# Values of two later attentions projected early and reloaded in 64-byte pieces; most of each following layer norm moved ahead

## The chip, the cores and the metric

The kernel runs on one core of one Trainium2 chip. The metric is the device time of one execution in microseconds, lower is better. The figure for the kernel before is the median of three runs.

## What is computed

A chain of eight residual layers on `x`, 2048 tokens of 256 numbers (8 batches of 256 tokens). Three are cross attentions to one and the same context of 8 x 256 rows of 192 numbers: 16 heads of 16 numbers, `L0x` (masked), `L2x` and `L3x`. What matters here:

```python
q = heads(layernorm(x) @ Wq)          # 16 heads of 16
k = heads(context @ Wk)
v = heads(context @ Wv)               # context is the same in all layers
out = softmax(q @ k.T * scale) @ v
x = x + out @ Wo + bo
# each attention is followed by a layer norm and a routed layer:
x = x + moe(layernorm(x))             # L0f: 8 experts, one per token; L2f: top 2; L3f: top 4 of 16
```

The values of `L2x` and `L3x` depend on the context and on weights alone, not on `x`.

## The kernel before

**Blocks.** The program is a row of blocks. In each block every engine has its own written-out list of instructions, and semaphores (`wait_ge`, `then_inc`) order the lists against each other. All engines meet at the end of a block.

**An attention (`xattn_phase`)** goes through 8 batches `b` of 256 tokens, each in 8 steps `k` of two heads. In a step TensorE (PE) scores the heads `2k, 2k+1` of batch `b+1` (L841) and the transposed scores of the same heads of batch `b` (L849). VectorE (DVE) takes the maximum of the first (L1103), ScalarE (ACT) the exponential of the second (L1022). There are two score banks, so PE waits for DVE's maximum of the head before last. Behind each pair of heads PE has one or two other pieces: queries at `k=1`, keys at 3, turned maxima (L879) at 0 and 4, values at 5 (L835), the turned-back output at 5 (L911), the output projection at 6 (L919), `weigh` (probabilities times values, L890) at 0, 2, 4 and 7. ACT's list at `k=4..6` is: copy the turned maxima (L1009), issue two small transfers of them (L1015), copy an output (L1029), two exponentials, copy the values out of the accumulator into `va` (L1003), copy the turned-back output (L1034), two exponentials. PE's output projection waits for L1034. Ahead of batch 0 there is a pass that only scores batch 0; in it PE waits at `k=2` for the loads of `wv`, `wo` and `bo`, then projects the values of batch 0.

`va` holds, for 2 batches, 2 key tiles and 16 heads, a slot of 32 numbers per head: 16 values, then ones (set by GpSimd, POOL, at L753), whose product gives the sum of the probabilities.

**Transfers.** SyncE (SP) issues per batch 6 transfers for the queries (`stack_queries`) and 6 for the keys (`stack_keys`), each of 128 pieces of 1 KB. One list, in order.

**L3x** overlaps with the end of the experts of L2f: its first two batches share DVE, POOL and the transfers with the gathering of expert rows (L1555, L1567).

**After each attention** comes `norm_phase` in a block of its own: statistics joined, a power on POOL, 16 tiles normalised on DVE (L262), turned by PE (L326), copied by ACT (L343), and router logits (L308) after every four tiles. PE opens the block with three matmuls on ones, `keep_busy` (L142).

**The first router (`softmax_router`)** then has a block in which DVE counts and places tokens. PE has one piece in it, two counting products (L1276, L1277). In the next block POOL scatters 16 tiles of rows to DRAM (L1744), ACT loads the first tile (L1676) once all are sent, PE turns it (L1609), and the experts run.

Of the kernel before, what the change touches and what calls it, by code (L numbers as in the profile page):

```python
# [66 lines left out]
first_made x_joined rows_summed sh_h_done sh_h_put sh_y_done sh_y_added""".split()  # L67
DMA_SIGNALS = """loaded weights_in even_expert_in odd_expert_in shifted_in stored shared_in
rows_sent scratch_zeroed even_part_in odd_part_in tile_stored quarter0_back quarter1_back quarter2_back
quarter3_back last_back output_weights_in local_weights_in affine_in keys_sent queries_sent rows_set key_weights_in query_weights_in mask_in first_context_in context_in first_x_in x_in ident_in first_keys_in second_keys_in third_keys_in even_queries_in odd_queries_in lower_max_in  # L70
upper_max_in lower_max_sent upper_max_sent router_in tile_in""".split()
# [147 lines left out]
def norm_phase(c, transposed=True, fetch=None, router=None, divide=None, turned_room=None, late=None):  # L219
# [10 lines left out]
    groups = BACK_GROUPS if late else NORM_GROUPS  # L230
# [3 lines left out]
    with ctx:  # L234
# [43 lines left out]
        def _(pool):  # L278
# [11 lines left out]
            if divide:  # L290
                pool.wait_ge(*normed(NT))
                divide.rest(pool)
# [6 lines left out]
        if transposed:  # L299
            @block.tensor  # L300
            def _(pe):
# [49 lines left out]
    for sgn, n in ((variance, len(groups)), (powered, len(groups)), (normed, NT)):  # L351
        sgn.spent(n)
# [142 lines left out]

def xattn_phase(c, tag, masked=False, scale=0.25, biased=False, scale_in=False, room=None):
# [29 lines left out]
    K_LOADS = 6 + 2 * masked  # L526
    with ctx:  # L527
# [24 lines left out]
        n_loads, n_query_loads, SCALES = 2 + biased, 1 + 2 * scale_in, 1 + scale_in  # L552
# [55 lines left out]
        def turn_rows(pe, b):  # L608
# [3 lines left out]
            if ahead and b < 2:  # L612
                pe.wait_ge(*k_rest(b + 2))
            elif b < 3:
# [10 lines left out]
        def project_keys(pe, b):  # L625
# [4 lines left out]
            if b == 2 and not ahead:  # L630
                pe.wait_ge(*v_put(1))
                if masked:
                    pe.wait_ge(*ctx_in[1](16))
# [106 lines left out]
        wv, wo = (sb(n, [P, KD, D]) for n in ("wv", "wo"))  # L740
# [8 lines left out]
        def _(pool):  # L749
# [31 lines left out]
            pool.wait_ge(*powered(len(GROUPS)))  # L781
# [5 lines left out]
        def _(sp):  # L787
            if not ahead:
# [4 lines left out]
            sp.dma_start(wv[:], dram[tag + "wv"]).then_inc(loaded.sem, 16)  # L793
# [32 lines left out]
        def _(pe):  # L826
# [119 lines left out]
            for k in range(STEPS):  # L946
                step(-1, k)
                if k == 2:
                    pe.wait_ge(*loaded(16 * n_loads))
                    project_values(0)  # L950
# [8 lines left out]
            for b in range(B):  # L959
                for k in range(STEPS):  # L960
# [20 lines left out]
                    elif k == 5:  # L981
                        if b + 1 < B:
# [16 lines left out]
        def _(act):  # L999
# [49 lines left out]
            put_values(0)  # L1049
# [5 lines left out]
            for b in range(B):  # L1055
                for k in range(STEPS):
# [20 lines left out]
                    elif k == 5 and b + 1 < B:  # L1077
# [11 lines left out]
        def _(dve):  # L1089
# [35 lines left out]
            def measure(b):  # L1125
                dve.wait_ge(*y_added(b + 1))
                for t in range(2):
                    tile_stats(c, 2 * b + t)
# [17 lines left out]
            for b in range(B):  # L1146
                for k in range(STEPS):
# [16 lines left out]
                    elif k == 7 and b:  # L1164
                        measure(b - 1)
                    if ahead and b < 2 and k in (2, 4, 6, 7):
                        t = LEAD_TILES + 4 * b + (2, 4, 6, 7).index(k)
                        measured = late.combine(dve, t)
                        if k == 7:
                            find_moments(dve, 3 + b, measured)  # L1170
            normalise_out(B - 1, 0)
            normalise_out(B - 1, 1)
            add(B - 1)
# [7 lines left out]
    for sgn in (variance, powered):  # L1181
        sgn.spent(len(GROUPS))
# [13 lines left out]
    for par in range(2):  # L1196
        q_in[par].spent(16 * 6 * (B // 2))
        max_in[par].spent(32 * B)
    for sgn, n in ((k_proj, 1), (k_put, 1), (k_rest, 1), (q_proj, 1), (q_put, 1), (q_rest, 1),
                   (normed, 1), (turned, 1), (x_put, 1), (v_proj, 1), (v_put, 1), (scored, HEADS),  # L1200
# [17 lines left out]
def softmax_router(c, tag, top, weights, slots, rows_back, firsts, prefetch, passed=None, shared=None):  # L1218
# [11 lines left out]
    with ctx:  # L1230
# [23 lines left out]
        def fetch(sp):  # L1254
# [10 lines left out]
            shared.spare[0:E, 8:16].rearrange("p a d -> p (a d)") if shared else None))  # L1265
# [3 lines left out]
        def _(pe):  # L1269
# [9 lines left out]
            if shared:  # L1279
                shared.fall(pe, 0)  # L1280

        @block.scalar
        def _(act):
# [3 lines left out]
            if shared:  # L1287
                shared.activate(act, 0)

# [180 lines left out]
def expert_phases(c, tag, room=None, nxt=None, routes=None):  # L1470
# [16 lines left out]
    with ctx:  # L1487
# [6 lines left out]
        b2 = c.sb("ex_b2", [P, 2, D], ctx=ctx)  # L1494
# [1666 lines left out]
```

## Time and profile before

| | us |
|---|---|
| median of three runs | 2425.33 (2424.93 to 2425.37) |
| the profiled execution, device time | 2422.08 |
| its span, first to last instruction | 2419.4 |
| PE busy in the span | 2185.0 |
| DVE busy | 1234.2 |
| ACT busy | 1060.2 |

The profiled execution is 3.3 us below the median, and 2.7 us of it lie outside the span. A row of the timeline gives the start in us from the beginning of the span, the duration of the merged group, engine, line, operation, output and inputs, the count, and in brackets how long the engine had been idle and what ended that. `PEld` is PE's loading of weights, which starts with the matmuls it is for. `SPq`, `ACTq` and `PEq` are the queues' own instructions, such as the issue of a transfer. PE's clock is given as the share of full speed that was granted: 1.00 is 2.4 GHz, 0.50 is 1.2 GHz.

### The profile page before, as it was taken

To read this page: it belongs to the slowest core of one execution; us is meant where nothing else is said; L and a number is where in the kernel's file an instruction comes from. 1 tells how busy PE (TensorE), PEld (TensorE's weight loads), DVE (VectorE), ACT (ScalarE), POOL (GpSimd) and SP (SyncE) were. 2 spreads that over 40 slices of the span, in tenths; PEclk is the share of its full clock that TensorE was granted. 3 is DMA by queue.
4 is the path that set the end of the run, shared out by engine and by line. 5 is a ranking of instruction groups with operands and counts; after the bars stand their busy time and mean duration, and the time that the engine had idled before them with its cause. 6 is when DMAs were issued, how large, how long until landed. Compare 5 with 4: busy or idle time off the path is not lost. (4 is left out here: it accounts for less than half of the span.)

```text
span 2419.4 us, 42215 instructions
## 1 busy us (share of the span) xinstructions
PE 2185.0 (90%) x13432; PEld 1623.6 (67%) x13433; DVE 1234.2 (51%) x3049; ACT 1060.2 (44%) x2619; POOL 526.7 (22%) x570
## 2 busy tenths in 40 slices
PE   8997499679897999898999998999999799889998
PEld 5664398444565874466886664679999466568887
DVE  5664200479886239886335764100000477477874
ACT  2663133314586333486523663124444156554332
POOL 2000200430122530123541000220000520065443
PEclk9999699799999999999999999999999799999999
DMA  6451142200000000000005421023331643100001
GB/s 166 146 174 73 63 161 106 66 18 0 27 0 22 22 18 0 27 1 16 1 17 97 80 42 77 35 87 113 109 109 37 140 87 76 22 20 27 20 27 35
DMA packets 95235, 142.72 MB, mean 59 GB/s; under 512 B 14368, under 2 KB 81792, under 8 KB 90112
## 3 DMA queue, kind: packets, MB, share of 16 engines
q1 hardware_dynamic: 79456, 118.79, 17.4%
q0 software_dynamic: 4608, 12.59, 1.8%
q10 hardware_dynamic: 11040, 9.67, 1.4%
q8 instruction: 73, 1.20, 0.2%
q14 instruction: 58, 0.48, 0.1%
HBM read 76.29 MB, written 26.21 MB: 42 GB/s over the span
## 5 line engine op out<-in xcount | busy, mean ns | idle before, releaser
L1103 DVE TENSOR_REDUCE xa_mx<-ps 128x2 f32<-128x512 f32 x384 | 247.1, 686 | 71.2 <-PE ps L841 69.1
L1022 ACT ACTIVATE xn_tok<-ps 128x512 f32<-128x512 f32 x384 | 211.1, 605 | 50.7 <-PE ps L849 47.9
L2379 PE MATMUL ps<-lo_w,lp_hs 128*128 128x512 f32 x384 | 174.3, 605 | 4.5 <-ACT lp_hs L2426 2.8
L841 PE MATMUL ps<-xa_ks,xa_qs 48*128 48x256 f32 (+1 forms) x768 | 157.4, 320 | 19.6 <-DVE xa_mx L1103 9.7
L142 PE MATMUL ps<-ones 128*128 128x384 f32 (+1 forms) x400 | 147.0, 492 | 29.0 <-PEq L527 5.7
L841 PEld LDWEIGHTS ps<-xa_ks,xa_qs 48*128 48x128 f32 (+1 forms) x768 | 105.4, 190 | 92.9 <-DVE xa_mx L1103 57.7
L1668 ACT ACTIVATE xn_T<-ps,ex_b 128x128 f32<-128x128 f32 x296 | 108.7, 367 | 132.8 <-PE ps L1620 112.6
L849 PE MATMUL ps<-xa_qs,xa_ks 49*128 49x256 f32 (+1 forms) x768 | 152.6, 318 | 4.5 <-ACT xn_tok L1022 4.5
L1700 DVE TENSOR_TENSOR room<-ps,ex_b 128x256 f32 x37 | 15.7, 425 | 257.2 <-PE ps L1627 250.3
L1620 PEld LDWEIGHTS ps<-xn_T,ex_w 128*128 128x128 f32 x1184 | 139.6, 194 | 4.5 <-issue 2.6
L1620 PE MATMUL ps<-xn_T,ex_w 128*128 128x128 f32 x1184 | 139.9, 277 | 2.4 <-issue 2.4
L2040 POOL TENSOR_TENSOR ge_hl<-ge_h,ge_hh 128x256 fp32r<-128x256 f32 x128 | 105.5, 845 | 139.1 <-ACT ge_hh L2020 139.0
L1627 PE MATMUL ps<-ex_w,xn_T 128*128 128x256 f32 x592 | 133.9, 379 | 0.0
L2379 PEld LDWEIGHTS ps<-lo_w,lp_hs 128*128 128x128 f32 x384 | 71.4, 192 | 88.1 <-issue 85.1
L142 PEld LDWEIGHTS ps<-ones 128*128 128x128 f32 x400 | 80.9, 225 | 64.8 <-issue 42.9
L1627 PEld LDWEIGHTS ps<-ex_w,xn_T 128*128 128x128 f32 x592 | 109.6, 190 | 13.4
L2635 ACT ACTIVATE lw_p<-xn_T,lw_nm 128x128 f32<-128x128 f32 (+1 forms) x256 | 113.7, 457 | 0.1
L849 PEld LDWEIGHTS ps<-xa_qs,xa_ks 49*128 49x128 f32 (+1 forms) x768 | 102.7, 188 | 12.9 <-ACT xn_tok L1022 7.6
L890 PE MATMUL ps<-xn_tok,xa_v 128*32 128x256 f32 x1536 | 105.3, 392 | 1.8 <-ACT xa_ot L1029 1.7
L2684 DVE CUSTOM_DVE_ANT_0 xn_T<-ps,la_mask 128x128 f32<-128x128 f32 (+1 forms) x256 | 75.8, 352 | 34.0 <-PE ps L2561 34.0
L2003 ACT ACTIVATE ge_gate<-ps 128x512 f32<-128x512 f32 x64 | 38.3, 599 | 119.3 <-PE ps L1968 119.3
L2077 DVE SCALAR_TENSOR_TENSOR x_res<-ps,gr_cw,x_res 128x256 f32<-128x256 f32 x208 | 86.0, 476 | 0.9 <-PE ps L1985 0.9
(390 smaller groups left out, 4973.6 us busy)
## 6 DMA issues: line engine op xcount, KB each, us to landing
xa_ks<-xa_khl SPq DMA_DIRECT2D x144, 128.0 KB
xa_qs<-xa_qhl SPq DMA_DIRECT2D x135, 128.0 KB, 3.7
ex_w<-in_L0f_w_dram SPq DMA_DIRECT2D x16, 1024.0 KB, 7.1
ex_w<-in_L2f_w_dram SPq DMA_DIRECT2D x16, 1024.0 KB, 6.9
ex_stage<-rows_in ACTq DMA_DIRECT2D x60, 128.0 KB, 2.1
ge_w<-in_L3f_w_dram SPq DMA_DIRECT2D x16, 384.0 KB, 3.0
rows_in<-zero SPq DMA_DIRECT2D x8, 640.0 KB, 3.9
rows_out<-zero SPq DMA_DIRECT2D x8, 640.0 KB, 5.3
```

The source lines that it names most:

```text
L142: self.nc.tensor.matmul(self.ps[:, bank, 0:wide * P], self.ones[:], self.ones[:].unsqueeze(1).to_broadcast([P, wide, P]), start=True, stop ...
L841: ins = nc.tensor.matmul(c.ps[:, M_BANK + h % 2, qt * S:(qt + 1) * S], qs[r:r + ROWS_M, b % Q_BUFS, n, qt * P:(qt + 1) * P], ks[r:r + ROWS ...
L849: ins = nc.tensor.matmul(c.ps[:, S_BANK + (HEADS * b + n) % 3, kt * S:(kt + 1) * S], ks[r:r + ROWS_S, b % K_BUFS, h // 2, kt * P:(kt + 1) ...
L890: ins = nc.tensor.matmul(c.ps[j * SLOT:(j + 1) * SLOT, O_BANK, 0:S], va[:, b % 2, kt, h], pT[:, h % SLOTS, kt], start=(kt == 0), stop=(kt ...
L1022: nc.scalar.activation(pT[:, h % SLOTS].rearrange("p k q -> p (k q)"), c.ps[:, S_BANK + (HEADS * b + n) % 3], ACT.Exp).then_inc(exped.sem, 1)
L1103: nc.vector.tensor_reduce(mx[:, half, :, col], c.ps[:, M_BANK + h % 2].rearrange("p (t n) -> p t n", t=2), AX_X, ALU.max).then_inc(max_put ...
L1620: ins = nc.tensor.matmul(c.ps[:, f % 4, 0:P], w1[:, buf, k, f * P:(f + 1) * P], xT[:, k], start=(k == 0), stop=(k == KD - 1))
L1627: ins = nc.tensor.matmul(c.ps[:, Y_BANK, 0:D], h[:, f], w2[:, buf, f], start=(f == 0), stop=(f == FC - 1))
L1668: nc.scalar.activation(h[:, f], c.ps[:, f % 4, 0:P], ACT.Relu if first else ACT.Silu, bias=0.0 if first else b1[:, buf, f:f + 1]).then_inc ...
L2040: nc.gpsimd.tensor_tensor(hl[:, g % 2, cols], h[:, g % 2, cols], hh[:, g % 2, cols].bitcast(F32), ALU.subtract).then_inc(h_rest.sem, 1)
L2379: ins = nc.tensor.matmul(c.ps[:, 3 * tt + n, :], hs[:, k, tt * P:(tt + 1) * P], wqkv[:, k, n * INNER:(n + 1) * INNER], start=(k == 0), sto ...
L2635: ins = nc.scalar.activation(pr[:, h % AHEAD, lo:hi], sc[:, h % AHEAD, lo:hi], ACT.Exp, bias=nm[:, h, n:n + 1], scale=-1.0, accum_out=rs[: ...
```

## The change

Three things.

1. `EarlyValues`: the weights of the values of L2x and L3x are loaded during the first norm, and all 16 groups (8 batches of two layers) are projected by PE in the first router's block (6 groups, behind the counting products) and in the scatter's block (10 groups, before the first tile is turned). ACT copies each group to `kept`; SP stores them to DRAM in two transfers of 2 MB, ahead of the experts.
2. L2x and L3x no longer project or copy values. `load_values(b)` brings them back with two transfers per batch, whose pieces are 64 bytes, one head's 16 numbers, into the slots of `va`. PE's `weigh` waits for them.
3. At the end of every attention DVE and POOL find the statistics of the first 14 tiles and normalise them (`normalise_early`, `put_early`), before the last batch is added; the norm block handles the last two tiles only, and its three opening `keep_busy` matmuls go.

```diff
+EARLY = NT - 2
-def norm_phase(c, transposed=True, fetch=None, router=None, divide=None, turned_room=None, late=None):
+def norm_phase(c, transposed=True, fetch=None, router=None, divide=None, turned_room=None, late=None, done=0):
-    groups = BACK_GROUPS if late else NORM_GROUPS
+    groups = BACK_GROUPS if late else ((done, NT),) if done else NORM_GROUPS
-                c.keep_busy(3 if router else 1, 5)
+                if not done:
+                    c.keep_busy(3 if router else 1, 5)
-                    pe.wait_ge(*normed(t + 1))
+                    if t >= done:
+                        pe.wait_ge(*normed(t - done + 1))
...
+class EarlyValues:
+    ROUTER_SHARE = 6
+    def fetch(self, sp):
+        for n, tag in enumerate(EARLY_VALUES):
+            sp.dma_start(self.wv[:, n], self.c.dram[tag + "wv"]).then_inc(self.w_in.sem, 16)
+    def project(self, pe, lo, hi):
+        c = self.c
+        pe.wait_ge(*self.w_in(32))
+        for n in range(lo, hi):
+            pe.wait_ge(*self.put(n - 3))
+            for kt in range(2):
+                at = n % B * S + kt * P
+                for k in range(KD):
+                    ins = c.nc.tensor.matmul(c.ps[:, n % 4, kt * D:(kt + 1) * D], c.ctxT[:, k, at:at + P],
+                                             self.wv[:, n // B, k], start=(k == 0), stop=(k == KD - 1))
+            ins.then_inc(self.made.sem, 1)
+    def keep(self, act, lo, hi):
+        for n in range(lo, hi):
+            act.wait_ge(*self.made(n + 1))
+            self.c.nc.scalar.copy(self.kept[:, n].rearrange("p k d -> p (k d)"), self.c.ps[:, n % 4]
+                                  ).then_inc(self.put.sem, 1)
+    def store(self, sp):
+        for n in range(2):
+            sp.wait_ge(*self.put(B * (n + 1)))
+            sp.dma_start(self.c.dram["early_values"][n], self.kept[:, B * n:B * n + B].rearrange("p b k d -> p (b k) d")
+                         ).then_inc(self.stored.sem, 16)
...
+            def load_values(b):
+                sp.wait_ge(*weighed(CH * (b - 1)))
+                for k in range(2):
+                    sp.dma_start(va[:, b % 2, k, :, 0:HD],
+                                 dram["early_values"][EARLY_VALUES.index(tag), :, 2 * b + k].rearrange(
+                                     "p (h d) -> p h d", h=HEADS)).then_inc(v_in[b % 2].sem, 16)
...
-            sp.dma_start(wv[:], dram[tag + "wv"]).then_inc(loaded.sem, 16)
+                sp.dma_start(wv[:], dram[tag + "wv"]).then_inc(loaded.sem, 16)
+            else:
+                sp.wait_ge(*mstep(2))
+                load_values(0)
...
                 if b + 2 < B:
                     stack_queries(sp, b + 2)
+                if not masked and b + 1 < B:
+                    load_values(b + 1)
                 if b + 3 < B:
                     stack_keys(sp, b + 3)
...
-                    pe.wait_ge(*v_put(b + 1))
+                    pe.wait_ge(*(v_put(b + 1) if masked else v_in[b % 2](32 * (b // 2 + 1))))
...
-                        if b + 1 < B:
+                        if masked and b + 1 < B:
                             project_values(b + 1)
...
+            def put_early():
+                dve.wait_ge(*powered(len(GROUPS) + 1))
+                dve.wait_ge(*weighed(CH * B))
+                for t in range(EARLY):
+                    nc.vector.tensor_scalar(c.xn[:, t], c.x[:, t], mean[:, t:t + 1], rstd[:, t:t + 1],
+                                            ALU.subtract, ALU.mult)
...
+            normalise_early(measured)
             normalise_out(B - 1, 0)
             normalise_out(B - 1, 1)
+            put_early()
             add(B - 1)
             measure(B - 1)
...
+            if values:
+                values.project(pe, 0, values.ROUTER_SHARE)
...
             sp.wait_ge(*zeroed(32 * B))
+            if values:
+                values.store(sp)
...
+            if values:
+                values.project(pe, values.ROUTER_SHARE, 2 * B)
             turn(0)
+            if values:
+                pe.wait_ge(*values.put(2 * B))
```

## Rows read from the trace of the kernel before

**Rows 1.** The page: busy us and share of the span by engine.

```profile
PE 2185.0 (90%) x13432; PEld 1623.6 (67%) x13433; DVE 1234.2 (51%) x3049; ACT 1060.2 (44%) x2619; POOL 526.7 (22%) x570
```

**Rows 2.** Timeline of L2x, all engines, steps 4 to 6 of one batch.

```profile
1336.53 1.20 ACTq L1015 DMA_DIRECT2D xa_qs<-xa_mxT  x2
...
1337.23 1.99 PE L835 MATMUL ps<-xa_wv,ctx_T 128*128 128x256 f32 x8
...
1338.04 1.09 ACT L1022 ACTIVATE xn_tok<-ps 128x512 f32<-128x512 f32 x2
...
1339.27 0.59 ACT L1003 COPY xa_v<-ps 128x512 f32<-128x512 f32 x1
...
1339.75 0.59 ACT L1034 COPY xa_onT<-ps 128x512 f32<-128x512 f32 x1
...
1340.39 1.59 PEld L919 LDWEIGHTS ps<-xa_wo,xa_onT 128*128 128x128 f32 x8 [0.26 <-ACT xa_onT L1034]
```

**Rows 3.** Timeline of L2x, PE alone: the values one batch later.

```profile
1358.47 1.99 PE L835 MATMUL ps<-xa_wv,ctx_T 128*128 128x256 f32 x8
```

**Rows 4.** Timeline of L2x: DVE in the opening pass and in batch 0.

```profile
1296.51 3.97 DVE L1103 TENSOR_REDUCE xa_mx<-ps 128x2 f32<-128x512 f32 x6 [1.08 <-PE ps L841]
```

```profile
1319.97 2.58 DVE L1103 TENSOR_REDUCE xa_mx<-ps 128x2 f32<-128x512 f32 x4 [1.02 <-PE ps L841]
```

**Rows 5.** Timeline of L3x's opening pass.

```profile
1918.45 1.81 POOL L753 MEMSET xa_v<- 128x2048 f32 x1
...
1918.85 0.43 SPq L801 DMA_DIRECT2D xa_wo<-in_L3x_wo_dram  x1
...
1924.59 3.78 PE L835 MATMUL ps<-xa_wv,ctx_T 128*128 128x256 f32 x8 [1.29 <-DMA xa_wo<-in_L3x_wo_dram]
```

**Rows 6.** Timeline: end of L0x and the norm behind it.

```profile
217.53 0.69 DVE L1123 TENSOR_TENSOR x_res<-x_res,ps 128x512 f32<-128x512 f32 x1 [4.82 <-PE ps L919]
...
219.39 3.21 PE L142 MATMUL ps<-ones 128*128 128x384 f32 x6 [1.90 <-PEq L527]
...
222.39 0.63 PE L326 MATMUL ps<-eye,xn_tok 128*128 128x128 f32 x2
...
223.24 0.63 PE L326 MATMUL ps<-eye,xn_tok 128*128 128x128 f32 x2
...
223.78 3.97 DVE L262 TENSOR_SCALAR xn_tok<-x_res,ln_mo_mean,ln_rstd 128x256 f32<-128x256 f32 x12 [0.85 <-POOL ln_rstd L287]
...
225.29 1.88 PE L308 MATMUL ps<-xn_T,ro_wr 128*8 128x512 f32 x4
```

**Rows 7.** Timeline: the first router and the scatter.

```profile
243.96 0.63 PE L1277 MATMUL ps<-ro_hot,ones 128*128 128x128 f32 x2
...
251.75 0.17 DVE L1368 CAST slots<-ro_place 128x16 uint32<-128x16 f32 x1
...
253.30 1.23 POOL L1744 DMA_INDIRECT rows_in<-xn_tok,slots  x1 [29.56 <-POOLq L1230]
...
273.37 0.96 POOL L1744 DMA_INDIRECT rows_in<-xn_tok,slots  x1 [0.30 <-issue]
...
277.82 0.69 PE L1609 MATMUL ps<-eye,ex_stage 128*128 128x128 f32 x2 [33.23 <-DMA ex_stage<-rows_in]
```

**Rows 8.** Busy us by stretch (PE, PEld, DVE, ACT, POOL), PE clock, DMA share, GB/s.

```profile
280.00:285.00 5.00, 4.97 (x23) 4.98 (x24) 0.00 (x0) 1.39 (x5) 0.00 (x0) 0.50 0.03 8
285.00:290.00 5.00, 5.00 (x31) 4.59 (x31) 0.00 (x0) 1.20 (x4) 0.00 (x0) 0.98 0.09 26
```

**Rows 9.** Transfers of four stretches: 219 to 222.9, 1340 to 1440, 301.1 to 302, the end.

```profile
q1 hardware_dynamic: 439, 0.08, 11.7%
```

```profile
q1 hardware_dynamic: 6222, 5.66, 31.9%
```

```profile
ex_stage<-rows_in ACTq DMA_DIRECT2D x1, 128.0 KB, 5.3
```

```profile
out_dram<-x_res SPq DMA_DIRECT2D x1, 2048.0 KB, 7.5
```

More of the change, by code:

```diff
@@ L350, in norm_phase @@
     stepped.spent(count[0])
-    for sgn, n in ((variance, len(groups)), (powered, len(groups)), (normed, NT)):
+    for sgn, n in ((variance, len(groups)), (powered, len(groups)), (normed, NT - done)):
         sgn.spent(n)
@@ L613, in turn_rows @@
                 pe.wait_ge(*k_rest(b + 2))
+            elif not masked:
+                pe.wait_ge(*k_rest(b + 1))
+                if b == 2:
+                    pe.wait_ge(*q_rest(2))
             elif b < 3:
@@ L629, in project_keys @@
                 pe.wait_ge(*q_rest(b))
-            if b == 2 and not ahead:
+            if b == 2 and masked:
                 pe.wait_ge(*v_put(1))
-                if masked:
-                    pe.wait_ge(*ctx_in[1](16))
+                pe.wait_ge(*ctx_in[1](16))
             for ch in range(KD):
@@ L1076, in _ @@
                         put_o(b, 1)
-                    elif k == 5 and b + 1 < B:
+                    elif k == 5 and masked and b + 1 < B:
                         put_values(b + 1)
@@ L1215, in rank_rule, with softmax_router @@
     step.link(dve, nc.vector.tensor_reduce(rank, gt, AX_X, ALU.add))
-def softmax_router(c, tag, top, weights, slots, rows_back, firsts, prefetch, passed=None, shared=None):
+def softmax_router(c, tag, top, weights, slots, rows_back, firsts, prefetch, passed=None, shared=None,
+                   values=None):
     nc, ctx = c.nc, ExitStack()
@@ L1288, in _ @@
                 shared.activate(act, 0)
+            if values:
+                values.keep(act, 0, values.ROUTER_SHARE)
         @block.vector
@@ L1494, in expert_phases @@
         b2 = c.sb("ex_b2", [P, 2, D], ctx=ctx)
+        values = EarlyValues(c, ctx) if first else None
         shared = None if first else SharedExpert(c, ctx, w1[:, 0], w2[:, 0], b1[:, 0], room)
@@ L1510, in prefetch @@
         def prefetch(sp):
+            if first:
+                values.fetch(sp)
             load(sp, 0, held(0))
@@ L1513, in prefetch @@
                 load(sp, 1, held(1))
-        softmax_router(c, tag, top, weights, slots, rows_back, firsts, prefetch, passed, shared)
+        softmax_router(c, tag, top, weights, slots, rows_back, firsts, prefetch, passed, shared, values)
         rows = c.sb("ex_rows", [P, tiles, D], ctx=ctx) if first else room
@@ L1596, in _ @@
             for_spare_tiles(sp, [(out_stored, 16)])
+            if values:
+                values.finish(sp)
             if ahead:
@@ L1634, in _ @@
                     shared.fall(pe, g)
+            if values:
+                values.project(pe, values.ROUTER_SHARE, 2 * B)
             turn(0)
+            if values:
+                pe.wait_ge(*values.put(2 * B))
             if shared:
@@ L1674, in _ @@
                     shared.activate(act, g)
+            if values:
+                values.keep(act, values.ROUTER_SHARE, 2 * B)
             act.wait_ge(*sent(16 * top * NT))
@@ L1761, in expert_phases @@
     put.spent(tiles + 1)
+    if values:
+        values.spent()
     if shared:
@@ L1922, in grouped_layer @@
         divide = Divide()
[L1923 removed]
+        norm_phase(c, fetch=fetch, router=(q.wr[:], E3, LG_BANK), divide=divide, done=EARLY)
         block = ctx.enter_context(nc.Block(no_gpsimd_drain=True))
```

67 lines of the change are left out of this document (47 added, 20 removed).

## The prediction

> **What bounds the kernel now.** I read the page first. PE is busy 90% of the span, the next engine half of it [rows 1], so at first sight every matmul taken out is time won. That share is an average, so I went on to the timelines of the stages that the change touches: a whole batch of L2x on all engines, the starts of L2x and L3x, the ends of the three attentions with the norms behind them, the first router and the scatter. Last came the transfers of short stretches, for the price of small packets.
>
> In the middle of an attention a batch lasts from 1337.23 to 1358.47, 21.2 us, and PE is busy almost all of it [rows 2, 3]. The values take 1.84 us of it (the row's 1.99 us less 0.15 us in which the last matmul's end overlaps with the next piece). But the reader should look at what PE waits for right after: the output projection at 1340.39 (its weight load in the row) waited for ACT's copy L1034. ACT is tightly packed there: two issues of transfers until 1337.73, an output copy, two exponentials from 1338.04, the values' copy at 1339.27, L1034 at 1339.75 [rows 2]. So PE and ACT both set the pace at this place.
>
> In the first router the bound is DVE's chain, which ends at 251.92; in the scatter it is POOL's row of 16 issues from 253.30 to 273.37 and two round trips, until PE turns the first tile at 277.82 [rows 7]. PE stands idle in both.
>
> **The change part by part.**
>
> *Full batches of the attentions.* PE loses 1.84 us. ACT loses one copy: its two exponentials end at 1338.04 + 0.97 = 1339.01, so L1034 can start there and not at 1339.75, 0.7 us earlier. PE would be ready before that: from 1337.23 it has 0.5 us of turning and 1.3 us of scores. So the output projection comes 0.7 us earlier, and all behind it. What is late next is ACT, and behind it DVE's maxima. There are four such batches in L2x (b = 1 to 4) and three in L3x (b = 2 to 4): 7 x 0.7 = 4.9 us. In the lighter ones (b = 5, 6, in both) the copy follows the exponentials without a gap, so only its own pace counts, 1339.75 - 1339.27 = 0.48 us: 4 x 0.48 = 1.9 us. Bounds for both: 0 and 1.84 us per batch. I take ACT's figure, since the row names ACT as what PE waited for. Batches 0 and 1 of L3x are filled by DVE, which also combines expert rows there: 0.
>
> *Start and batch 0 of L2x.* DVE stood idle for 1.08 and 1.02 us behind PE's value projections [rows 4]; these idles go: 2.1 us.
>
> *Start of L3x.* SP now waits for POOL's filling of `va` (1920.26) before it issues anything; then come two value loads, `bo`, `wo`. `wo` is issued some 3.3 us later than at 1918.85 and has 4096 small packets ahead of it. PE waits for it at k = 2. At 17 ns a packet (below) the packets take 4.2 us on 16 engines, of which 1.9 us pass before `wo` is issued. `wo` took 5.7 us to land (1918.85 to 1924.55, where PE's wait of 1.29 us ended) and would land at 1922.2 + 5.7 + 2.3 = 1930.2. Before, the next scores could begin at 1928.3, since the projection took 3.7 us at PE's lower clock [rows 5]. Cost 2 us. Bounds: -3.7 us (nothing waits, the projection is gone) and +19 us (the packets at 82 ns).
>
> *The value loads.* 16 loads of 2048 packets per attention, 4096 packets a batch. The trace has no row of many 64-byte packets. In the stretch before the first expert weights arrive, 439 packets of 60 to 512 bytes took 11.7% of 16 engines over 3.9 us, 7.3 us in all, so 16.6 ns each. In the attention 6222 packets, nearly all of 1 KB, took 31.9% of 100 us x 16, 82 ns each [rows 9]. At 16.6 ns the loads of a batch take 4.2 us, the key and query transfers (12 x 128 packets at 82 ns) 7.9 us: 12.1 us of 20.5, all hidden, with a batch of slack. At 82 ns they take 21 us, in sum 29 us, and bind. I take 16.6 ns, as these packets are the nearest in size. SP has two issues more per batch, about 1 us, of a queue that is idle for 12 of 21 us. Queued behind them are the keys, which are wanted more than a batch later.
>
> The Trainium skill speaks against the loads: DMA: Bandwidth & Descriptors, Specifications, says that below 512 B the engine does read-modify-write and misses line rate. It is one of the rivals. The trace so far leans the other way by the 16.6 ns, but no stretch of it queues thousands of such packets.
>
> *The three norms.* PE opened the block at 219.39 with 3.2 us of `keep_busy`; the logits of the first four tiles began at 225.29, 5.9 us later. Now PE turns at once. At the lower clock a tile with its filler takes 223.24 - 222.39 = 0.85 us, so four tiles and the fifth's turn take 3.8 us: logits 2.1 us earlier, behind which the block is PE's own work [rows 6]. Three norms, same pattern: 6.3 us. Bounds: 0 (the router weights come only now, or the clock rises later without the filler) and 3 x 3.0 = 9 us (the whole first turn's shift). The 14 tiles normalised ahead take 14 x 0.33 = 4.6 us on DVE (3.97 us for 12), from 212.71 to 217.4. They are hidden by PE's last output projection, for whose result DVE stood idle from 212.71 to 217.53 [rows 6]. The cover is exact: whatever quickens that projection shows the rest.
>
> *Projection in the router.* PE's counts end at 243.96 + 0.63 = 244.6 [rows 7]. Then come 6 groups, 1.84 us each at full clock and 3.7 us at half clock [rows 2, 5]. PE comes from idleness; when the experts started from idleness the clock was 0.50 for about 5 us [rows 8]. PE starts again with its counts, just before 243.96, so by about 248 it is at 2.4 GHz: one group at half clock, five at full, end near 257.4, ACT's copy 258.0. The block now ends there and not at 251.92: +6.1 us. POOL's scatter stands behind the block's end, so all of it is on the path. Bounds: 3.7 us (full clock at once: 11.0 us of projection and 0.6 of copy against DVE's 7.3) and 15 us (half clock throughout).
>
> *Projection in the scatter.* Ten groups, 18.4 us, against 24.5 us from block start to the first turned tile: hidden. *The stores.* Two of 2 MB, 7.5 us each by the final store [rows 9]. The first lies under POOL's issues. The second starts near 279, as the last scatter leaves; then the last landing and the load of the first tile share the engines with it. Such a load took 5.3 us behind 2 MB of weights [rows 9]. It takes 2.0 us otherwise. I take 2.5 us, bounds 0 and 2 x 3.3 = 6.6.
>
> **Sum.** -4.9 - 1.9 - 2.1 + 2.0 - 6.3 + 6.1 + 2.5 = -4.6 us. The profiled execution, 2422.1 us, would take 2417.5; against the median of 2425.3, which is 3.3 us above it, 2420.7.
>
> **The rivals.**
>
> *PE alone bounds.* Each of the 12 batches b = 1 to 6 then gives 1.84 us, 22.1 us in place of 6.8: 2405 us. For it: PE's share of 90%. Against it: PE's wait on L1034 and ACT's packed list [rows 2].
>
> *The projections run at half clock.* 6 x 3.7 = 22 us in the router (+15), 37 us in the scatter against 24.5 (+12), so 19 us more than assumed: 2440 us, slower. It decides from about 10 us, that is from three groups more at half clock on the path. For it: both blocks find PE at 0.50. Against it: dense work brought it to 0.98 within 5 us [rows 8].
>
> *The small packets bind.* By the rule above, each costs as much as one of 1 KB: 29 us a batch against 20.5, for 14 batches 119 us: 2540 us. It starts to cost at (20.5 - 7.9) x 16 / 4096 = 49 ns a packet. For it: three fifths of the 1 KB packets' price is enough. Against: 16.6 ns.
>
> *Half clock in the attentions.* PE gets about 1 us more idle per batch at steps 5 and 6. If that brings a spell of 3 us at half clock in every second batch, 1.5 us each, some 7 of them, +10 us: 2431 us. It decides from three spells. Nothing in [rows 2] speaks for it but the idle time itself.
>
> **How the numbers follow.** The forecast's case has 0.42 (its own range 2414 to 2428), PE alone 0.20, half clock in the projections 0.12, small packets 0.08, half clock in the attentions 0.18. The difference that a measurement of this kernel can tell from no change is about 0.2%, 4.9 us. The forecast sits just at that bound, so its case is shared between faster and same. Faster: 0.22 + 0.20 = 0.42. Same: 0.18 and 0.13 of the spells' case, 0.31. Slower: 0.27. The range of 8 in 10 leaves out the packets' case and the far ends of the half clock and of PE alone: 2405 to 2437.
>
> **What would show it.** L1034 starts right behind two exponentials, and PE waits about 1 us for it; a batch of L2x lasts 20.5 us. The first scatter begins 6 us later against the counting products, and PE's clock is 0.50 only for its first group. The load of the first tile takes 4 to 5 us. The logits begin 3.8 us after each norm block. The value loads' packets take 15 to 25 ns. The forecast is wrong if ACT's list in a batch packs otherwise, if the scatter isn't what follows the router, or if `weigh` waits for its values.

## The result and the profile after

The changed kernel took 2435.2 us (median of 6 runs, 2430.3 to 2439.8), the kernel before 2425.4 beside it (6 runs, 2420.5 to 2429.2). The ratio is 1.0046, with a 95% interval of 1.0029 to 1.0062: slower by 0.46%. A second measurement, with the experiments, gave 1.0037 (1.0023 to 1.0052). The prediction had 2421 us and leant to faster; its wide range, up to 2437, still holds the result.

The profiled execution of the changed kernel was the slowest of its six (2439.78 us), that of the kernel before took 2422.08, so the traces differ by 17.7 us where the medians differ by 9.8. Stages are compared below by their starts in the traces; a cost is believed where several kernels' traces repeat it.

The page of the changed kernel, engines and small packets, answers to [rows 1]:

```profile
PE 2209.2 (91%) x13414; PEld 1640.7 (67%) x13415; DVE 1234.4 (51%) x3049; ACT 1060.6 (44%) x2619; POOL 525.6 (22%) x570
...
DMA packets 161571, 151.11 MB, mean 62 GB/s; under 512 B 80448, under 2 KB 147872, under 8 KB 156192
```

PE has nearly the same number of matmuls, since the projections only moved, and yet 24 us more of busy time. That extra time is the first sign: many of the same matmuls were slower.

A full batch in the middle of L2x, from one copy of the turned-back output to the next (timeline), answers to [rows 2, 3]:

```profile
1376.82 0.61 ACT L1112 COPY xa_onT<-ps 128x512 f32<-128x512 f32 x1
...
1396.36 1.09 ACT L1100 ACTIVATE xn_tok<-ps 128x512 f32<-128x512 f32 x2
...
1397.32 0.61 ACT L1112 COPY xa_onT<-ps 128x512 f32<-128x512 f32 x1
...
1397.98 0.51 PEld L996 LDWEIGHTS ps<-xa_wo,xa_onT 128*128 128x128 f32 x3 [0.58 <-ACT xa_onT L1112]
```

The copy (L1034 before, L1112 now) starts right behind two exponentials, and the batch lasts 20.50 us instead of 21.24: here the forecast holds. But the first such copy comes 83.4 us after the start of L2x (SP's load of `wk`) and not 77.5. The stretches of L2x's start show why (columns as in [rows 8]), first the changed kernel, then the kernel before at the same work:

```profile
1299.00:1304.00 5.00, 4.18 (x19) 1.86 (x17) 3.28 (x6) 0.00 (x0) 3.08 (x3) 1.00 1.07 141
1305.00:1314.00 9.00, 8.84 (x26) 5.40 (x25) 4.26 (x8) 0.70 (x2) 1.26 (x1) 0.50 0.00 1
...
1332.00:1341.00 9.00, 9.00 (x64) 5.08 (x62) 3.47 (x6) 4.63 (x11) 0.65 (x1) 0.50 0.79 101
...
1360.00:1400.00 40.00, 37.39 (x334) 24.73 (x326) 28.19 (x55) 24.96 (x54) 2.53 (x2) 1.00 0.70 83
```

```profile
1290.00:1295.00 5.00, 4.90 (x22) 2.66 (x21) 3.43 (x6) 0.00 (x0) 2.92 (x3) 1.00 1.05 136
1296.00:1305.00 9.00, 8.58 (x43) 5.29 (x42) 7.47 (x13) 1.84 (x4) 1.27 (x1) 1.00 0.00 1
...
1323.00:1332.00 9.00, 8.71 (x84) 5.73 (x83) 5.52 (x11) 6.47 (x15) 0.00 (x0) 1.00 0.08 20
```

In the opening pass the scores wait for DVE's maxima. Between most of them stands a short filler (matmuls on ones, L142 in both kernels); at `k=2` the value projection had filled that wait, and now nothing does. PE was busy 4.90 us of 5 before, and 4.18 after. In the next 9 us the clock is at 0.50 (1.2 GHz), and PE gets through 26 matmuls instead of 43. It happens again at 1332. In the middle of L2x the clock stays at 1.00.

The Trainium skill, TensorE: Matmul & The Clock Gate, "A second HAM failure mode: psum-queue depth-cycling", tells of a kernel in which frequent short idles between groups of matmuls made the clock swing between its two levels. With that the trace agrees in part: none of PE's waits in L2x's scores for DVE was over 0.9 us, but in the 5 us shown ahead of the first fall there was a single one, of 0.86 us.

L3x's opening pass (timeline), answers to [rows 5]:

```profile
1933.45 1.81 POOL L815 MEMSET xa_v<- 128x2048 f32 x1
...
1938.62 0.43 SPq L876 DMA_DIRECT2D xa_wo<-in_L3x_wo_dram  x1
...
1944.68 0.80 PE L918 MATMUL ps<-xa_ks,xa_qs 48*128 48x256 f32 x4 [5.95 <-DMA xa_wo<-in_L3x_wo_dram]
```

PE still waits for the output weights, which are issued 5.2 us after the filling of `va` begins and not 0.4 us. It waits 5.95 us, where 1.29 us were left to wait before.

The end of L0x and the norm (timeline), answers to [rows 6]:

```profile
215.05 4.60 DVE L1223 TENSOR_SCALAR xn_tok<-x_res,xa_mo_mean,xa_rstd 128x256 f32<-128x256 f32 x14
...
220.34 0.69 DVE L1202 TENSOR_TENSOR x_res<-x_res,ps 128x512 f32<-128x512 f32 x1 [0.69 <-PE ps L996]
...
222.20 0.66 PE L331 MATMUL ps<-eye,xn_tok 128*128 128x128 f32 x2 [1.90 <-PEq L585]
...
226.14 1.88 PE L311 MATMUL ps<-xn_T,ro_wr 128*8 128x512 f32 x4
```

DVE's 4.60 us end at 219.65, just before the last result; the logits begin 3.9 us after the block opens and not 5.9.

The router and the scatter (timeline), answers to [rows 7]:

```profile
244.36 0.63 PE L1377 MATMUL ps<-ro_hot,ones 128*128 128x128 f32 x2
244.79 13.06 PE L527 MATMUL ps<-ev_w,ctx_T 128*128 128x256 f32 x48
...
257.89 0.58 ACT L534 COPY ev_v<-ps 128x512 f32<-128x512 f32 x1 [1.14 <-PE ps L527]
...
259.61 1.23 POOL L1861 DMA_INDIRECT rows_in<-xn_tok,slots  x1 [35.66 <-POOLq L1330]
...
279.68 0.96 POOL L1861 DMA_INDIRECT rows_in<-xn_tok,slots  x1 [0.30 <-issue]
284.74 0.41 ACTq L1793 DMA_DIRECT2D ex_stage<-rows_in  x1
286.82 0.69 PE L1720 MATMUL ps<-eye,ex_stage 128*128 128x128 f32 x2 [10.33 <-DMA ex_stage<-rows_in]
```

From the counts to the first scatter it is 15.25 us, before 9.34: +5.9. From the last scatter's issue to the load of the first tile it is 5.06 us; the kernel before took 2.42. That is the second store of 2 MB, issued at 277.13. From the load's issue to PE's turn it is still 2.1 us.

How much longer each stage lasts than in the trace before, in us; in brackets the summed length of the stretches at half clock that begin in that stage. One of 6.8 us that begins 0.8 to 1.1 us ahead of L2x is left out there: all traces of the table have it but that of the filler. The column "L0f" is norm, router, scatter and experts; "L2f" likewise; "L3x" begins with the load of its key weights, 36 to 39 us ahead of its block. The second column has the time of the profiled execution and, in brackets, the kernel's median.

| trace | us | L0x | L0f | L2x | L2f | L3x | L3f |
|---|---|---|---|---|---|---|---|
| before | 2422.1 (2425.4) | 0 | 0 | 0 (14) | 0 | 0 (41) | 0 |
| the change | 2439.8 (2435.2) | +2.8 | +6.2 | +6.6 (41) | -2.7 | +6.6 (72) | -1.0 |
| the change again | 2442.1 (2431.3) | +1.7 | +6.2 | +6.6 (41) | -2.8 | +10.0 (75) | -0.9 |
| norms alone | 2416.4 (2413.7) | +2.8 | -3.4 | -1.2 (3) | -2.2 | +0.8 (44) | -0.9 |
| no value loads | 2431.0 (2435.9) | +0.2 | +4.2 | +6.6 (41) | -2.8 | +3.1 (61) | -1.0 |
| filler | 2412.7 (2426.9) | +0.7 | +4.2 | -5.1 (3) | -6.0 | 0.0 (34) | -2.6 |
| half the filler | 2420.9 (2420.6) | +0.3 | +4.2 | -4.4 (7) | -6.1 | +7.2 (65) | -1.0 |
| last combination | 2406.1 (2409.0) | +1.0 | -2.3 | -4.9 (3) | -6.1 | -1.5 (51) | -1.0 |

L0x is almost the same code in all, so its column shows how much a stage moves by chance. L1x and L1f, the stages between L0f and L2x, stay within 1 us everywhere. The filler's trace is 14 us under its median, so its row says the least; half the filler's, which was taken at its median, repeats it in L2x. L2f is 3.3 us shorter still in the kernels with filler: 1.7 us of it lie ahead of the first scatter, since the norm no longer opens in a stretch at half clock that began in L2x, the rest in a fall of 3.4 us in its experts that isn't there.

### The profile page after: what moved, and what is told of

The parts are those of the page before. It is cut to its first block and busy times, and to the rows that moved or that the text cites. A ratio compares the mean times of both kernels' runs of the same rounds, so it can differ in the third digit from the quotient of the medians.

```text
span 2438.0 us, 42165 instructions
## 1 busy us (share of the span) xinstructions
PE 2209.2 (91%) x13414; PEld 1640.7 (67%) x13415; DVE 1234.4 (51%) x3049; ACT 1060.6 (44%) x2619; POOL 525.6 (22%) x570
## 3 DMA queue, kind: packets, MB, share of 16 engines
q1 hardware_dynamic: 145792, 127.18, 20.2%
## 5 line engine op out<-in xcount | busy, mean ns | idle before, releaser
L918 PE MATMUL ps<-xa_ks,xa_qs 48*128 48x256 f32 (+1 forms) x768 | 165.3, 334 | 34.7 <-DVE xa_mx L1182 11.0
L918 PEld LDWEIGHTS ps<-xa_ks,xa_qs 48*128 48x128 f32 (+1 forms) x768 | 110.4, 200 | 112.7 <-DVE xa_mx L1182 66.1
L142 PE MATMUL ps<-ones 128*128 128x384 f32 (+1 forms) x382 | 142.6, 498 | 23.6 <-PEq L149 4.8
L926 PE MATMUL ps<-xa_qs,xa_ks 49*128 49x256 f32 (+1 forms) x768 | 159.2, 326 | 4.5 <-ACT xn_tok L1100 4.5
L142 PEld LDWEIGHTS ps<-ones 128*128 128x128 f32 x382 | 79.4, 232 | 56.0 <-issue 35.6
L1815 DVE COPY ex_rows<-ps 128x256 f32 x19 | 8.1, 424 | 154.8 <-PE ps L1738 147.9
```

Source lines behind the costliest of these rows:

```text
L142: self.nc.tensor.matmul(self.ps[:, bank, 0:wide * P], self.ones[:], self.ones[:].unsqueeze(1).to_broadcast([P, wide, P]), start=True, stop ...
L918: ins = nc.tensor.matmul(c.ps[:, M_BANK + h % 2, qt * S:(qt + 1) * S], qs[r:r + ROWS_M, b % Q_BUFS, n, qt * P:(qt + 1) * P], ks[r:r + ROWS ...
L926: ins = nc.tensor.matmul(c.ps[:, S_BANK + (HEADS * b + n) % 3, kt * S:(kt + 1) * S], ks[r:r + ROWS_S, b % K_BUFS, h // 2, kt * P:(kt + 1) ...
```

## The experiments

They were timed in three groups, each on another chip, against the kernel before on the same chip, with 5 to 12 executions of each kernel. Ratios are to the kernel before, and kernels of different groups are compared by their ratios alone.

**The norms alone.** The kernel before with `normalise_early`, `put_early` and `done=EARLY`.

> The kernel before with the early normalisation alone: 14 tiles normalised at the end of each attention, the norm block's filler dropped; the values are projected in the attentions as before. The prediction's term says -6.3 us (bounds 0 and -9), 2419 us beside 2425.3. If this part is worth less because DVE's 14 operations come out from under the last output projection, or because the norm block without its filler stays longer at half clock, it is between 2421 and 2425 and the logits come less than 2 us earlier.

Measured 2413.7 us, ratio 0.9965 (0.9953 to 0.9978): by the ratio 8.5 us faster. The forecast's -6.3 is inside the interval. This part of the change does what it was costed at; that it does more isn't shown.

**The values alone.** The change without the early norm.

```diff
-            normalise_early(measured)
             normalise_out(B - 1, 0)
             normalise_out(B - 1, 1)
-            put_early()
             add(B - 1)
...
-        norm_phase(c, fetch=fetch, router=(q.wr[:], E3, LG_BANK), divide=divide, done=EARLY)
+        norm_phase(c, fetch=fetch, router=(q.wr[:], E3, LG_BANK), divide=divide)
```

> The change without the early normalisation: values projected early and loaded in 64-byte pieces. If the norms give their 6.3 us independently of the rest, this is 6 us above the changed kernel: 2441 us, so the early values alone cost 16 us where the prediction had them at +1.7. If the norms' gain was eaten by the rest (half clock that falls elsewhere), it is near 2435.

Measured 2442.7 us, ratio 1.0083 (1.0070 to 1.0096): 20.2 us slower. The two parts about add up: +0.83% and -0.35% make +0.48%, where the change had +0.46% and +0.37%. So the early values cost about 18 us more than the +1.7 that the prediction gave them.

**Filler where the projections stood.**

```diff
+            def fill_step(b):
+                if b:
+                    pe.wait_ge(*k_rest(min(b + 3, B)))
+                pe.wait_ge(*q_rest(min(b + 2, B)))
+                for kt in range(2):
+                    at = b * S + kt * P
+                    for k in range(KD):
+                        nc.tensor.matmul(c.ps[:, W_BANK, kt * D:(kt + 1) * D], c.ctxT[:, k, at:at + P],
+                                         wo[:, k], start=(k == 0), stop=(k == KD - 1))
...
+                    else:
+                        fill_step(0)
...
+                        elif b + 1 < B:
+                            fill_step(b + 1)
```

> The change, with eight matmuls of the old projection's size (context by output weights, result never read) put back on PE at the places in L2x and L3x where the value projections stood; ACT copies nothing. Theory of the clock (the removed matmuls leave PE waiting, and the granted clock falls to half in the first batches): the windows at 0.50 near the start of L2x (10 + 10 + 4 us in the changed kernel) go away, L2x is back to the 210 us of the kernel before or some us less, and the whole is about 2427, 8 us below the change. Rival (the 64-byte transfers hold up what PE waits for, or contend with it): PE has more to do and the transfers are the same, so the time is that of the change or up to 20 us more, 2435 to 2455.

Measured 2426.9 us, ratio 1.0013 (1.0003 to 1.0023). More work for PE made the kernel 6 to 8 us faster. L2x has 3 us at half clock instead of 41 and is 11.7 us shorter. The start of L2x in its trace:

```profile
1295.00:1300.00 5.00, 5.00 (x24) 2.94 (x22) 3.34 (x6) 0.00 (x0) 0.27 (x1) 1.00 0.42 57
1301.00:1310.00 9.00, 8.57 (x48) 5.65 (x48) 7.87 (x14) 2.85 (x6) 1.27 (x1) 1.00 0.23 54
```

The text of the expectation says eight matmuls: they are four of the program, which the profile records as eight.

**No value loads.** The values stay out of L2x and L3x: the buffer keeps its filling, `weigh` waits for none, and the results are wrong. Only the time is of use.

```diff
             def load_values(b):
-                sp.wait_ge(*weighed(CH * (b - 1)))
-                for k in range(2):
-                    sp.dma_start(va[:, b % 2, k, :, 0:HD],
-                                 dram["early_values"][EARLY_VALUES.index(tag), :, 2 * b + k].rearrange(
-                                     "p (h d) -> p h d", h=HEADS)).then_inc(v_in[b % 2].sem, 16)
+                pass
...
-                    pe.wait_ge(*(v_put(b + 1) if masked else v_in[b % 2](32 * (b // 2 + 1))))
+                    if masked:
+                        pe.wait_ge(*v_put(b + 1))
```

> The change without the loads of the values in L2x and L3x: the values stay at what the buffer was filled with, projections and stores remain. Theory of the clock: L2x keeps its spells at half clock and its time; only the start of L3x wins back the 1.4 us by which the output weights came late, and part of its 6 us wait at half clock: 2431 to 2435. Rival (transfers): L2x falls to the forecast's, about 12 us less than in the change, and the whole to 2420 to 2424.

Measured 2435.9 us, ratio 1.0054 (1.0041 to 1.0067): no gain at all. The same stretches of L2x in this kernel:

```profile
1294.00:1299.00 5.00, 4.04 (x19) 1.95 (x18) 3.54 (x6) 0.00 (x0) 2.80 (x3) 1.00 1.03 134
1300.00:1309.00 9.00, 8.84 (x25) 5.31 (x24) 3.99 (x8) 0.95 (x2) 1.26 (x1) 0.50 0.00 1
```

The clock falls at the same place without any of the 64-byte packets. This and the filler together settle it for L2x: the projections' absence costs the time, not the transfers' presence.

**Three groups in the router, thirteen in the scatter** (`ROUTER_SHARE = 3`).

> The change with three of the sixteen projection groups in the router and thirteen in the scatter, in place of six and ten. Theory (the router's groups stand on the path, the scatter's do not): in the changed kernel PE's counts end at 244.8 and its half clock at 250, where 1.4 groups are done; the other 1.6 take 2.8 us, the copy 0.6, so the block ends at 253.4 in place of 258.5, 5.1 us earlier; thirteen groups at 1.73 us end 22.5 us after the scatter's block starts, before the first tile's load is due at 24.5. The time is 5 us below the change, ratio to before about 1.0025. Rival (the scatter's projections bind too): the first tile is turned as late as in the change, and the time is that of the change, 1.0046.

Measured 2428.6 us, ratio 1.0021 (1.0007 to 1.0035). In its trace the first scatter follows the counts by 9.35 us, as before the change, so three groups hide behind DVE's chain:

```profile
242.22 0.63 PE L1377 MATMUL ps<-ro_hot,ones 128*128 128x128 f32 x2
...
251.57 1.23 POOL L1861 DMA_INDIRECT rows_in<-xn_tok,slots  x1 [29.56 <-POOLq L1330]
```

L1x starts 0.6 us later than before the change, where the change had +9.0. Of these 8.4 us, 6.5 lie in L0f and the rest in L0x, which this edit doesn't touch. More than the 5.1 us came out in L0f, since the second store now started as the last scatter had landed, and from the last scatter's issue to the load's it was 2.42 us again. By the times, the interval overlaps that of the change.

**The stores later.**

```diff
-            if values:
-                values.store(sp)
             experts(sp, store, load_next, (0, E // 2 - 1))
+            if values:
+                values.store(sp)
             experts(sp, store, None, (E // 2 - 1, E // 2))
```

> The change with the two stores of 2 MB moved on SP's queue from the scatter to behind the first fifteen sixteenths of the expert loop of L0f. Theory: in the changed kernel the last scatter's landing took 5.06 us from its issue to the next load's issue, where it took 2.42 us before, since the second store ran beside it; this goes, 2.6 us below the change, ratio 1.0035. Rival (the landing is late for another reason): the last scatter still takes 5 us, no difference; or the stores collide with the expert rows' stores at their new place, 2 us worse than the change.

Measured 2435.4 us, ratio 1.0050 (1.0037 to 1.0064): no gain. At the old place it did what was expected, 2.42 us again from the last scatter to the load:

```profile
276.23 0.96 POOL L1861 DMA_INDIRECT rows_in<-xn_tok,slots  x1 [0.30 <-issue]
278.65 0.41 ACTq L1793 DMA_DIRECT2D ex_stage<-rows_in  x1
```

At the new place a tile's load queued behind the 4 MB. First PE's wait there (the waits by cause: total us, times, longest), then the stretch:

```profile
PE ps L1720 <- DMA ex_stage<-rows_in: 3.2, 1, 3.2
```

```profile
386.00:396.00 10.00, 6.78 (x42) 6.10 (x41) 0.42 (x1) 2.59 (x9) 0.00 (x0) 0.80 1.00 374
```

PE stood 3.2 us and came back at a lower clock. The 2.6 us saved were paid back with more, some 4 us: L0f is +7.6 us here and +6.2 in the change.

**Half the filler.** One `kt` in place of two.

> The change with half the filler of the earlier run: two matmuls in place of four (0.92 us in place of 1.84) where the value projections stood. Theory of the clock, with the dose in between: if half the work is enough for the clock, the spells at 0.50 in L2x and L3x go as with the whole filler, and the seven full batches keep their 0.7 us each, 5 us better than the whole filler: ratio 0.999 to 1.000. If it isn't enough, spells stay and the ratio is between 1.0013 and 1.0046. Rival (only the waits' pattern matters, not the clock): no difference from the whole filler, 1.0013.

Measured 2420.6 us, ratio 0.9991 (0.9981 to 1.0000), 5 us better than the whole filler by the ratios. Seven full batches at 0.7 us each would give that, and the distances between output copies bear the 0.7 out: with the whole filler 21.17 to 21.19 us in L2x and 20.74 in L3x, with half of it mostly 20.5 and 20.1. L2x's start again, and a batch in its middle:

```profile
1294.00:1299.00 5.00, 4.90 (x22) 2.47 (x20) 3.42 (x6) 0.00 (x0) 2.93 (x3) 1.00 1.04 137
1300.00:1309.00 9.00, 8.61 (x31) 5.29 (x30) 6.09 (x12) 0.95 (x2) 1.26 (x1) 0.81 0.00 1
...
1327.00:1336.00 9.00, 8.72 (x87) 5.73 (x84) 5.25 (x11) 6.21 (x14) 0.00 (x0) 1.00 0.56 84
```

L3x keeps its loss (65 us at half clock). This filler uses the output weights and waits for them there; but the whole filler did so too, and its L3x has 34 us, so that this wait is the cause isn't shown.

**The combination:** three groups in the router, stores later, half the filler, and L3x's start as in the run after next, with a short filler at `k=2`.

> All the repairs in one kernel: three groups in the router (-5), stores behind most of the experts (-2.6), half the filler in the batches (-7 or more), and at the start of L3x the output weights issued ahead of the values and not waited for in the first scores, where PE stood for 5.95 us (-6). By their sum 20 us below the change, ratio 0.996 to 0.998. If the clock finds other places to fall, as the first scores of L3x are still without much work for PE, it ends near 1.000.

Measured 2412.3 us, ratio 0.9967 (0.9956 to 0.9978), inside what the sum of the repairs gave.

**The combination with the stores back in the scatter.**

> The combination before this one, with the two stores back in the scatter. Theory: behind the expert loop they cost more than they saved (L1x began 4.8 us later than in the kernel before, where three groups in the router alone gave -0.3); in the scatter, with thirteen groups there, the second store starts only as the last scatter has landed. So 5 us below the combination: ratio 0.9945 to 0.995. Rival (the late start of L1x in the combination is another half-clock stretch that has nothing to do with the stores): the same as the combination, 0.9967.

Measured 2409.0 us, ratio 0.9953 (0.9940 to 0.9966), 13.9 us below the kernel before and the fastest of all; 3 us below the first combination by the ratios, where 5 were expected. L1x starts 7.5 us earlier than in the first combination. The intervals of the two overlap, so the gain itself rests on the traces. It is not shown that the early values pay in this kernel: the norms alone gave 0.9965 (0.9953 to 0.9978), which overlaps too.

**L3x's start alone.**

```diff
-            else:
+            elif not ahead:
                 sp.wait_ge(*mstep(2))
                 load_values(0)
...
                 stack_keys(sp, 2)
+                sp.wait_ge(*mstep(2))
+                load_values(0)
...
                 if k == 2:
-                    pe.wait_ge(*loaded(16 * n_loads))
                     if masked:
+                        pe.wait_ge(*loaded(16 * n_loads))
                         project_values(0)
...
+                        if b == 0 and not masked:
+                            pe.wait_ge(*loaded(16 * n_loads))
```

> The change with one edit: at the start of L3x the output weights are issued ahead of the value loads, and PE waits for them only in batch 0, not in its first scores. No filler. Theory: the 5.95 us of PE's wait go, and with them part of the 31 us at half clock that began at the block's start; L3x is 6 us shorter, ratio 1.002. Rival (DVE's maxima or the half clock set the pace of these scores): the wait goes but less than 3 us come out, 1.0035 to 1.0046.

Measured 2430.2 us, ratio 1.0031 (1.0019 to 1.0042). In its trace PE waits for no transfer there, and the first output copy of L3x comes 58.0 us after the block's start, 3.3 us earlier than in the change. By the ratios 1 to 4 us came out, though the intervals overlap, so the rival's "less than 3 us" isn't excluded: the wait is gone, but the pass still ran at the lower clock for 27 us.

**Filler in the middle only.** `fill_step` for batches 3, 4 and 5 alone.

> The change with the whole filler only in three middle batches of L2x and L3x (where the values of batches 3, 4 and 5 stood), none at the starts and none in the light batches. Theory of the clock: the changed kernel's L2x had no stretch at half clock in these batches, so the filler has nothing to win there; six places, each at most 1.14 us (1.84 less the 0.7 that ACT leaves): 0 to 7 us above the change, ratio 1.0046 to 1.007, and L2x keeps its spells at its start. Rival (the filler helps wherever it stands): two fifths of the whole filler's effect, ratio 1.003.

Measured 2434.0 us, ratio 1.0038 (1.0025 to 1.0051), the same as the change beside it (1.0037). Where the clock had not fallen, filler buys nothing. It cost nothing measurable either, the low end of what was expected. L2x still has 34 us at half clock, though its trace is 3.6 us shorter than the change's. That isn't the filler's doing: the first output copy, ahead of any filler, already comes 4.2 us earlier, as no stretch at half clock spans L2x's start there and the first one behind it lasts 6.8 us and not 10.2.

**The change again.**

> The changed kernel once more, beside the others: 1.0046 within its interval of 1.0029 to 1.0062; L2x and L3x with the same stretches at half clock as in its first profile, which was of its slowest run, and the first attention some 2 us shorter than there.

Measured 2431.3 us (6 runs, 2427.0 to 2442.1), ratio 1.0037 (1.0023 to 1.0052). L2x has the same seven stretches at half clock, each within 0.3 us of its place. The first attention is 1.1 us shorter, not 2.

## Why the prediction was wrong

*Full batches of L2x and L3x, -4.9 us.* Right in mechanism and size, where the clock held. In the last combination's trace the distances between output copies are 20.49, 20.50 and 20.51 us in L2x (before 21.24, 21.23, 21.23) and 20.07 twice in L3x (before 20.80), and in the change's trace ACT is what PE waits for. One distance fell from 20.98 to 19.24, which looks like PE's whole 1.74 us, but before it held a stretch at half clock (first row); at the same work the kernel with the norms alone, which still projects there, had none (second row) and took 19.73 us, behind one of 21.41. The two together fell from 41.14 to 39.75, 0.7 us each.

```profile
1418.00:1422.00 4.00, 4.00 (x31) 2.10 (x31) 2.04 (x5) 1.44 (x3) 0.00 (x0) 0.57 0.72 100
```

```profile
1417.00:1421.00 4.00, 4.00 (x38) 2.76 (x37) 2.79 (x5) 1.99 (x5) 0.00 (x0) 1.00 0.67 97
```

*Light batches, -1.9 us.* Too much even where the clock held: 17.56 became 17.44 and 14.54 became 14.51 in L2x, 17.58 became 17.14 in L3x. L2x's batches gave 3.1 us against the norms alone, of the 3.8 forecast. In the change itself the two of L2x became 19.13 and 16.05, 1.5 us longer each, with stretches at half clock in them.

*Start and batch 0 of L2x, -2.1 us.* **This is the step that failed.** The prediction saw DVE wait for PE there and took the projections out as pure gain, with the clock left as it was. What they also did was to keep PE at work while DVE's maxima set the pace. Without them the granted clock fell to 0.50 for 10 us in the opening pass, for 10 us in batch 0 and for shorter stretches later. The start became 5.9 us longer, the batch behind it 0.9, the two light ones 3.1 together; the three full ones became 3.2 us shorter. The whole of L2x is +6.6 us where -5.9 was forecast; with filler it was -4.4 to -5.1. Of the 2.1 us themselves the kernels with half the filler, whose clock mostly held, show 0.3 and 0.6 at the start.

The prediction did name this as a rival, "half clock in the attentions", with 0.18 and some 10 us. Its mechanism decided, but it was put in the wrong place: at steps 5 and 6 of every second batch, in stretches of 3 us. The idle time that mattered was at the start of L2x, where the scores already waited for DVE, and in the light batches, where PE waited up to 1.3 us for ACT. That its 2431 us lies near the measured 2435 is in part luck, as its places and sizes were others. The rival held against itself that only the idle time spoke for it; at L2x's start nothing else was needed.

*Start of L3x, +2.0 us.* The wait for the output weights was forecast nearly right: the first scores behind the output weights came 11.7 us after the block's start, forecast 12.2, before 10.3. It went with more than itself: 31 us from the block's start ran at half clock (before 20), and the first output copy came 3.1 us later. L3x came out at +6.6 us, of which 2.0 lie ahead of the block, in a longer stretch at half clock that the kernel with the norms alone shows too.

*Value loads, hidden.* Right. In the 6.1 us behind the first loads the queue carried 4621 packets, nearly all of them the values', and in 20 us of full batches 5760; the kernel before had 1624 in a like stretch:

```profile
q1 hardware_dynamic: 4621, 0.49, 81.0%
...
q1 hardware_dynamic: 5760, 1.75, 78.5%
```

```profile
q1 hardware_dynamic: 1624, 1.47, 43.0%
```

The first is 0.810 x 6.1 x 16 / 4621 = 17.1 ns a packet, forecast 16.6. In the batches, with 4096 small packets and 1664 others at the price that they have in the kernel before, it is (0.785 - 0.430 x 1664 / 1624) x 20 x 16 / 4096 = 27 ns, below the 49 ns at which they would bind. The rival of the small packets fell, and the run without the loads agrees.

*The three norms, -6.3 us.* Right: -8.5 alone, with 5.3 to 11.4 in its interval. By the traces L0f's norm gave 2.5 us, L2f's 2.2 to 2.8, L3f's only 1.0, together 5.7 to 6.3. In L3f the logits come 2.6 us earlier, and what takes most of it back lies behind them; POOL's pieces there are the likely cause, which no run tested.

*Projection in the router, +6.1 us.* Right: +5.9, with half clock from 243.1 to 249.9, where 248 was forecast; PE had stood idle for 4.6 us before its counts. In five of the nine traces with six groups it was only 4.6 to 4.8, as the half clock ended sooner against the counts. The lower bound of 3.7 us leaves out the copy that it names; with it the bound is 4.3. The rival of projections at half clock throughout fell. That a smaller share would hide wholly was to be had from the same numbers and was not drawn.

*Projection in the scatter hidden, stores 2.5 us.* Right in size, 2.7, but not in place: the late part was the last scatter's landing, not the load of the first tile.

*The sum.* The forecast of -4.6 us became +8.4 to +9.8, a miss of 13 to 14. L2x accounts for 12.5 of it by itself. L3x adds 8 to 11 by the change's two traces, 4 by that without loads, and the norms give up to 2 back; these two traces took 4.6 and 10.8 us more than their kernels' medians, so they hold more than the miss. The filler, whose results nobody reads, brings the whole to 1.0013, and half of it to 0.9991. The rival "PE alone bounds" was right for no full batch.

What stays open: why these stretches and not others fell. The falls at L2x's start stand within 0.3 us of the same place in seven traces without filler, so they aren't chance; in the eighth kernel without filler at the start, that with filler in the middle, they come 0.7 and 4 us sooner. But busy shares like 37.39 of 40 us kept the full clock, and the runs here don't say how much idle is too much.

## What to carry to other kernels

A matmul taken out of a stretch where PE waits for another engine saves little there and can cost the clock of the following 10 us, as it did here. Before removing PE work, look at PE's busy share and the granted clock around each place that it leaves, above all in opening passes and short last batches; where PE already waits, put cheap filler in its stead; here half the removed length was enough in L2x, and filler where the clock had held bought nothing. And a large store has no free place by itself: ask which load or landing is behind it at the new place too.

## What the runs showed of the hardware

Many 64-byte packets cost 17 ns each of one transfer engine where they were nearly alone in the queue and 27 ns among packets of 1 KB, a fifth to a third of the 85 ns of those (0.430 x 20 x 16 / 1624). Small pieces were cheap here, and 131072 bytes in 2048 of them landed in a median of 5.0 us.

The granted clock fell to 0.50 behind a single idle of 0.86 us in the change's trace, in a stretch in which PE was otherwise at work (seven traces have the fall at the same place), and stayed there for 10.2 us although PE was busy 8.84 of the next 9 us. An idle doesn't always bring a fall: in the kernel before, one of 1.52 us in a light batch of L2x was followed by 16 us at 1.00.
